# Kronecker experts, down half: one 64x128 product for two neighbouring tokens, table slices on ScalarE, six banks for the down gathers

**Profile.** The page is one execution under the profiler, slowest core; times in us unless marked ns, Lnnn a source line. Parts: engine busy times, 40 slices in busy tenths (PEclk is TensorE's granted clock), DMA queues, the critical chain, the costliest instruction groups (busy, mean ns, idle before and its releaser), DMA issues. The chain is left out here.

```text
span 2507.8 us, 55610 instructions
## 1 busy us (share of the span) xinstructions
PE 2225.1 (89%) x23606; PEld 1287.0 (51%) x23606; DVE 1801.6 (72%) x3049; ACT 1334.5 (53%) x2262; POOL 334.3 (13%) x191
## 2 busy tenths in 40 slices
PE   7999999999999797899999999978989676766765
PEld 4522222222222265477777777767555365656554
DVE  1888888888888066598999999973669656565555
ACT  3477777777777656455455555543222343433332
POOL 4300000000000011300000000000214633342420
PEclk9999999999999999999999999989999898898998
DMA  7453232242210110000000000010011301112110
GB/s 185 128 82 40 27 47 31 27 52 27 30 23 1 33 51 1 34 1 1 1 1 1 1 1 1 1 39 1 1 65 68 118 20 40 50 37 53 36 45 19
DMA packets 83716, 88.94 MB, mean 35 GB/s; under 512 B 18947, under 2 KB 67750, under 8 KB 82342
## 3 DMA queue, kind: packets, MB, share of 16 engines
q1 hardware_dynamic: 83494, 85.79, 15.9%
HBM read 60.19 MB, written 25.17 MB: 34 GB/s over the span
## 5 line engine op out<-in xcount | busy, mean ns | idle before, releaser
L420 DVE TENSOR_REDUCE top<-scores 128x1 f32<-128x1024 f32 x512 | 602.5, 1218 | 110.1 <-PE scores L256 110.0
L403 ACT ACTIVATE XT<-front 128x512 f32<-128x512 f32 x1024 | 552.7, 599 | 154.7 <-PE front L267 142.2
L267 PE MATMUL front<-qs,ks 99*128 99x512 bf16 x1024 | 348.2, 384 | 9.1 <-ACT XT L403 5.0
L256 PE MATMUL scores<-ks,qs 96*128 96x512 bf16 x1024 | 343.1, 382 | 4.9 <-DVE top L420 4.9
L267 PEld LDWEIGHTS front<-qs,ks 99*128 99x128 bf16 x1024 | 97.8, 97 | 326.2 <-ACT XT L403 236.1
L1090 DVE SCALAR_TENSOR_TENSOR both<-both,picks,expd 128x1024 f32<-128x1024 f32 x128 | 161.8, 1274 | 0.0
L1010 ACT ACTIVATE act_t<-pw_e 128x1024 f32<-128x1024 f32 x32 | 32.8, 1026 | 234.3 <-PE pw_e L920 234.3
L256 PEld LDWEIGHTS scores<-ks,qs 96*128 96x128 bf16 x1024 | 100.5, 98 | 100.5 <-DVE top L420 12.1
L1083 DVE TENSOR_TENSOR both<-sim 128x1024 f32<-128x1024 f32 x128 | 150.5, 1218 | 0.0
L981 ACT ACTIVATE expd<-both,shift 128x1024 f32<-128x1024 f32 x128 | 137.8, 1139 | 3.6 <-DVE both L1083 3.2
L784 POOL TENSOR_SCALAR X<-X,rstd_t,shift_t 128x256 f32<-128x256 f32 x32 | 17.4, 561 | 850.4 <-DVE shift_t L690 850.4
(11 more groups left out here) (335 smaller groups left out, 3757.8 us busy)
## 6 DMA issues: line engine op xcount, KB each, us to landing
qs<-q_parts SPq DMA_DIRECT2D x96, 128.0 KB, 6.8
ks<-k_parts SPq DMA_DIRECT2D x96, 128.0 KB, 7.4
hot_d<-kept_xt SPq DMA_DIRECT2D x112, 64.0 KB, 2.0
q_parts<-spare SPq DMA_DIRECT2D x16, 384.0 KB, 3.0
k_parts<-spare SPq DMA_DIRECT2D x16, 384.0 KB, 2.9
X<-in_x SPq DMA_DIRECT2D x8, 512.0 KB, 8.6
kept_x<-Z SPq DMA_DIRECT2D x4, 1024.0 KB, 3.9
kept_xt<-XT SPq DMA_DIRECT2D x8, 512.0 KB, 3.5
```

The source lines that it names most:

```text
L256: mm = pe.matmul(scores[:, slot, half * CH:(half + 1) * CH], qs[0:STACK, u % SLOTS, h, q * P:(q + 1) * P], ks[0:STACK, u % SLOTS, h, half ...
L267: pe.matmul(scores_t[:, n % BANKS, :], ks[0:ROWS, u % SLOTS, h, kb * P:(kb + 1) * P], qs[0:ROWS, u % SLOTS, h, qh * CH:(qh + 1) * CH], sta ...
L403: act.activation(probs[:, t % DEPTH, h, :], scores_t[:, n % BANKS, :], ACT.Exp, scale=float(HD) ** -0.5).then_inc(probs_ready, 1)
L420: dve.tensor_reduce(top[:, n % TOPS:n % TOPS + 1], scores[:, slot, :], AX.X, ALU.max).then_inc(job_read, 1)
```

**Starting point.**

- time, median of 3 runs: 2518.2 us (2516.67 to 2520.31)
- profiled execution: 2509.62 us, span 2507.8 us
- TensorE busy, matmuls: 2225.1 us (89%)
- VectorE, ScalarE, GpSimd busy: 1801.6, 1334.5, 334.3 us
- the Kronecker part: from 1965.58 us to the end

**Computes.**

```python
def kmoe(x_flat, W_router, A, B, scale, bias, d_in1, d_in2, d_out1, d_out2, top_k):
    logits = x_flat @ W_router.T
    vals, idx = jax.lax.top_k(logits, top_k)
    probs = jax.nn.softmax(vals, axis=-1)
    xs = x_flat.reshape(-1, d_in1, d_in2)
    Ag = A[idx]
    Bg = B[idx]
    Y = jnp.einsum('nkoi,nij,nkpj->nkop', Ag, xs, Bg)
    out = jnp.einsum('nkop,nk->nop', Y, probs).reshape(-1, d_out1 * d_out2)
    return out * scale + bias
x_flat = x.reshape(-1, D1 * D2)
h = kmoe(x_flat, W_up, A_up, B_up, scale_up, bias_up, D1, D2, F1, F2, TOP_K)
h = jax.nn.gelu(h, approximate=False)
y = kmoe(h, W_down, A_down, B_down, scale_down, bias_down, F1, F2, D1, D2, TOP_K)
```

**Modification.** In `down`, each first product takes two neighbouring pairs' rows at once: the weights are 64x128 (`h` of two rows), the data 64x128 (`g3` of the same two), and the result fills 128 partitions by 128 columns, of which the two blocks that mix the rows are never read. There are half as many first products. The two partition halves of the input go to two banks, so that a group of 8 pairs takes two banks and the four banks hold two groups. Second products keep their number and shape; they run two groups behind. VectorE's scaling of the output has two instructions of 256 columns for each bank in place of four of 128, and the evicting copies to `tb` keep their sizes.

In the up gathers the table slices are copied by ScalarE, behind its own bank copy, and no more by VectorE. The down gathers go round six PSUM banks in place of four. The order of `ohd`'s columns changes, with two ScalarE copies for three.

```diff
@@ -2030,14 +2030,17 @@
         def up_pair(c, phase, i):
             return (c * 2 + phase) * JOBS // 2 + i // 2
 
+        def down_bank(phase, i):
+            return ((phase - 2) * JOBS + i) % RING
+
         def first_bank(g):
             return g % RING
 
         def second_bank(g):
             return (g // 2 + 2) % (RING // 2) * 2 + g % 2
 
-        def place(g, i):
-            return g % 2 * 4 + g % 4 // 2 * 2 + i
+        def middle_bank(g):
+            return g % 2 * K2
 
         @block.sync
         def _(sp):
@@ -2154,9 +2157,6 @@
 
             pe.sem_inc(kept_act, 2)
             pe.sem_inc(kept_dve, 2)
-
-            def ring_free(g):
-                pe.wait_ge((kept_act, kept_dve)[g % 2], (g - ROOMS) // 2 + 3)
 
             def gather_up(c, phase):
                 pe.wait_ge(ohu_ready, 2 * c + 1 + phase)
@@ -2255,13 +2255,14 @@
                     pe.wait_ge(b_down_landed, 16 * (c + 1))
                 for i in range(0, JOBS, 2):
                     g = gather_number(c, phase, i)
-                    ring_free(g)
-                    ring_free(g + 1)
+                    if (phase - 2) * JOBS + i >= RING:
+                        pe.wait_ge(kept_act, (g - RING) // 2 + 3)
+                        pe.wait_ge(kept_dve, (g - RING) // 2 + 3)
                     for f in range(2):
                         for u in range(2):
                             for r2 in range(2):
                                 half = slice(u * W2, (u + 1) * W2)
-                                mm = pe.matmul(ring[r2 * W2:(r2 + 1) * W2, (g + u) % ROOMS, f * K2 * P:(f + 1) * K2 * P],
+                                mm = pe.matmul(ring[r2 * W2:(r2 + 1) * W2, down_bank(phase, i + u), f * K2 * P:(f + 1) * K2 * P],
                                                down_tables[phase - 2][half, i + f, :],
                                                ohd[half, 3 - phase, r2, :, :].rearrange("p k n -> p (k n)"),
                                                start=True, stop=True)
@@ -2273,40 +2274,39 @@
                 pe.wait_ge(kept_dve, (c * GATHERS + 4 * JOBS) // 2 + 2)
                 pe.wait_ge(blanked, 1)
                 pe.wait_ge(h_kept, 4 * (c + 1))
-                for d in range(DOUBLES + 1):
-                    if d < DOUBLES:
-                        n = c * GROUPS + 2 * d
-                        if n >= ROOMS:
-                            pe.wait_ge(t_act, n - 2)
-                            pe.wait_ge(t_dve, n - 2)
-                        for i in range(G):
-                            for o in range(2):
-                                g = 2 * d + o
-                                pair = i % T.CLASSES * W1 + g // 4 * 8 + place(g, i // T.CLASSES)
-                                for r2 in range(2):
-                                    half, to = slice(r2 * W2, (r2 + 1) * W2), (r2 + o) % 2 * W2
-                                    mm = pe.matmul(ring[to:to + W2, g % ROOMS, i * W2:(i + 1) * W2], h[half, pair, :],
-                                                   g3[half, pair, :], start=True, stop=True)
-                                if i == G - 1:
-                                    mm.then_inc(t_ready, 1)
-                    if d:
-                        for g in (2 * d - 2, 2 * d - 1):
-                            n = c * GROUPS + g
-                            pe.wait_ge(t_act, n + 1)
-                            pe.wait_ge(t_dve, n + 1)
-                            bank = n // 4
-                            if bank >= 2 and g % 4 == 0:
-                                pe.wait_ge(y_kept, bank - 1)
-                            for i in range(2):
-                                for k in range(K2):
-                                    for cl in range(T.CLASSES):
-                                        col = place(g, i) * W2
-                                        mm = pe.matmul(ring[cl * W1:(cl + 1) * W1, ROOMS + bank % 2, col:col + W2],
-                                                       g2[:, cl * W1 + g // 4 * 8 + place(g, i), k * W1:(k + 1) * W1],
-                                                       tb[:, g % ROOMS, i, cl, k, :, :].rearrange("p r s -> p (r s)"),
-                                                       start=(k == 0), stop=(k == K2 - 1), skip_group_check=True)
-                            if g % 4 == 3:
-                                mm.then_inc(y_ready, 1)
+                for g in range(GROUPS + 2):
+                    n = c * GROUPS + g
+                    if g < GROUPS:
+                        if n >= 2:
+                            pe.wait_ge(t_act, n - 1)
+                            pe.wait_ge(t_dve, n - 1)
+                        for cl in range(T.CLASSES):
+                            pair = cl * W1 + 2 * g
+                            for r2 in range(2):
+                                half = slice(r2 * W2, (r2 + 1) * W2)
+                                mm = pe.matmul(ring[:, middle_bank(g) + r2, cl * P:(cl + 1) * P],
+                                               h[half, pair:pair + 2, :].rearrange("p n f -> p (n f)"),
+                                               g3[half, pair:pair + 2, :].rearrange("p n f -> p (n f)"),
+                                               start=True, stop=True)
+                        mm.then_inc(t_ready, 1)
+                    if g >= 2:
+                        g_ = g - 2
+                        if g_ >= GROUPS - 2:
+                            pe.wait_ge(t_act, n - 1)
+                            pe.wait_ge(t_dve, n - 1)
+                        bank = (n - 2) // 4
+                        if bank >= 2 and g_ % 4 == 0:
+                            pe.wait_ge(y_kept, bank - 1)
+                        for r2 in range(2):
+                            for k in range(K2):
+                                for cl in range(T.CLASSES):
+                                    col = (r2 * 4 + g_ % 4) * W2
+                                    mm = pe.matmul(ring[cl * W1:(cl + 1) * W1, ROOMS + bank % 2, col:col + W2],
+                                                   g2[:, r2 * W2 + cl * GROUPS + g_, k * W1:(k + 1) * W1],
+                                                   tb[:, g_ % ROOMS, r2, cl, k, :, :].rearrange("p r s -> p (r s)"),
+                                                   start=(k == 0), stop=(k == K2 - 1), skip_group_check=True)
+                        if g_ % 4 == 3:
+                            mm.then_inc(y_ready, 1)
 
             def turn_back(c):
                 pe.wait_ge(y_kept, (c + 1) * GROUPS // 4)
@@ -2344,11 +2344,27 @@
                         ring[:, g % ROOMS, :].rearrange("p (f n) -> p n f", n=P))
             first = i % 2 * JOBS + i // 2 * 2
             return ((g3, g2)[phase - 2][:, :, :].rearrange("p n (k s) -> p k n s", k=K2)[:, :, :, first:first + 2],
-                    ring[:, g % ROOMS, :].rearrange("p (s k n) -> p k n s", k=K2, n=P))
+                    ring[:, down_bank(phase, i), :].rearrange("p (s k n) -> p k n s", k=K2, n=P))
+
+        def middle_of(g):
+            return ring[:, middle_bank(g):middle_bank(g) + 2, :].rearrange("p b (c o k s) -> p (b c) o k s", o=2, k=K2, s=W1)
 
         @block.scalar
         def _(act):
+            def take_slices(c, phase, i):
+                if i >= JOBS:
+                    phase, i = phase + 1, i - JOBS
+                if phase == 2:
+                    return
+                if c and phase and i < 2:
+                    act.wait_ge(a_up_landed, 16 * c)
+                act.copy(slices[:, i // 2 % 2, :, :],
+                                up_tables[phase][:, i // 2 * PER_BANK:(i // 2 + 1) * PER_BANK, :]).then_inc(slices_ready, 1)
+
             def gather(c, phase):
+                if phase == 0:
+                    take_slices(c, 0, 0)
+                    take_slices(c, 0, 2)
                 if c == 0 and phase == 1:
                     act.wait_ge(spilled, 16 * SPILLS)
                 for i in range(0, JOBS, 2):
@@ -2356,6 +2372,9 @@
                     act.wait_ge(gathered, g + 1)
                     dst, src = gather_into(phase, g, i)
                     act.copy(dst, src).then_inc(kept_act, 1)
+                    if phase < 2:
+                        act.wait_ge(gathered, g + 2)
+                        take_slices(c, phase, i + 4)
 
             def up(c):
                 for g in range(0, GROUPS, 2):
@@ -2387,20 +2406,17 @@
                 act.wait_ge(gap_ready, c + 3)
                 act.activation(gate_d[:, :, :], gap_d[:, :, :], ACT.Sigmoid).then_inc(gate_ready, 1)
                 act.wait_ge(hot_d_turned, 2 * c + 2)
-                kept = ohd[:, 0, :, :, :].rearrange("p r k (m o i) -> p r k m o i", o=2, i=4)
-                got = pr[:, 0, :].rearrange("p (r k m o i) -> p r k m o i", r=2, k=K2, o=2, i=4)
-                act.copy(kept[:, :, :, :, 0, :].rearrange("p r k m i -> p (r k) m i"),
-                         got[:, :, :, :, 0, :].rearrange("p r k m i -> p (r k) m i"))
```

(53 more changed lines are left out.)

**Predicted.** The down products were taken as bound by TensorE's instruction rate, the up gathers as waiting for VectorE's slice copies. 20 + 12 + 5 + 2 = 39 us, less a little for overlaps, gave 2518.2 - 37 = 2481 us, 8 in 10 between 2468 and 2500.

**Effect.** The edit saved 1.3% of the run time.

The changed kernel took 2485.49 us (median of 4 runs, 2481.39 to 2488.4) against 2518.38 us for the kernel before (2516.67 to 2520.31): a ratio of 0.9868, 95% interval 0.9851 to 0.9885, 32.9 us less. A second series on another chip gave 2481.29 against 2520.75 us, ratio 0.9844 (0.9828 to 0.986).

A forecast was written before the change was run, and what follows sets the result against it.

The forecast's parts named there:

- the direction: Whole kernel: faster by over 0.2% with chance 0.93, within 0.2% 0.03, slower 0.04.
- the rate of instructions: Down products: TensorE gets an instruction about every 14 ns; 96 matmuls for a double group need 2.66 us, against 3.54 us.
- 58 ns for an instruction: Down products: a 64x128 first product costs half of a full 128x128 one's 117 ns; 32 make 1.87 us.
- the feared way to the other side: Down products: the halves don't run side by side, 117 ns each, some 60 us lost, about 2540 us; slower had chance 0.04.
- the 2.97 of the sum: Down products: TensorE's own need for a double group, 1.87 us of first products with 1.10 us of second ones.
- the term of 20 us: Down products: 0.6 to 0.8 us less for each of 32 double groups, say 20 us, all on the path.
- The slices and the earlier start: Up gathers: some ten held slice copies go, 12 us; each chunk's first gather no longer waits behind VectorE's scaling, about 5 us.
- VectorE's layer norm, as forecast: Up gathers: of the 38.0 us wait for VectorE's slice copies, the rest, behind the layer norm, stays.
- The six banks: Down gathers: six banks take away some of the wait for copies, 3 us at most; 2 us in the sum.

**Why the prediction was right.**

The time was forecast at 2481 us in a range of 2468 to 2500 and came out at 2485.5 and 2481.3; the direction and the main mechanisms held. The sizes of two terms were off, the wide products' too high and the banks' too low. That the total came so near is partly luck, for these two errors cancel.

**The main cause** is that three stages of the Kronecker part became shorter. The down products lost the gaps in which TensorE waited for its own instructions, and with the wide products alone the kernel took 2503.7 us against 2520.4, 14 to 17 us less. Table slices copied by ScalarE are no longer held up while GpSimd works, nor stand behind VectorE's output scaling: with the slices put back on VectorE the changed kernel took 2495.4 us, 10 to 14 us more. Six banks for the down gathers brought 8 to 12 us: four banks alone put back gave 2493.1 against 2481.3 us on one chip, and two kernels with the slices on VectorE that differ in the banks alone took 2503.7 and 2495.4. In the profiles the whole Kronecker part went from 542.2 to 513.3 and 511.0 us.

**The down products were bound by the rate of instructions.** That was read from gaps called issue in straight code, and from 3.54 us that pass for some 128 matmuls and their loads (the trace has 127). It held. The kernel before with half the first products, each of 64x64 weights against 128 columns, leaves TensorE's own work for a double group almost as it was. It took 2489.4 us, 29 us less by the ratio, and a gap came every 126 matmuls wherever they fell in the code. From gap to gap passed 3.57 and 3.85 us, though the gaps themselves were 0.49 and 0.74 us there and 1.10 and 1.24 before the change: a block of instructions takes its time, whatever work is in it, up to that time. The Trainium skill, "Runtime: NRT & Kernel Launch", section "Instruction fetch mechanics", says that each engine's instructions come in blocks of 256. The trace comes near it: 126 or 127 matmuls with as many loads, 252 to 254 recorded instructions, lie between gaps. The same section has the cost of crossing a block as mostly hidden; here it isn't, as the gaps of 1.10 and 1.24 us before the change show.

**The wide product was expected at 58 ns for an instruction and took 68.** The estimate was half of a full-width product's 117 ns. The two halves did run side by side, so the feared way to the other side (117 ns, some 2540 us) did not come. But 16 instructions take 1.09 us, which is 68 ns. For two groups the engine then needs 3.35 us, not the 2.97 of the sum, and with the wide products alone the down products went from 121.7 us to 112.3 and not to about 102. So the term of 20 us was worth some 9 us in the profiles and 14 to 17 us in the kernel's time; a part of that difference is that the profiled execution before was 8.8 us under its median. The width took back a part of what the lower count gave: the kernel with half the first products, whose weights are half as wide, had 100 us there.

**The slices and the earlier start** were put at 12 + 5 us. The profiles show 13.2 us in the up gathers and 5.1 us in the start of the next gather, and the kernel's time 10 to 14. This term was sized rightly to within the spread of the runs. The held copies took mostly 1.3 to 1.9 us against 0.21 while GpSimd spread rows, and ScalarE's took 0.30 us in the same place. The Trainium skill, "SBUF — State Buffer", section "SBUF: two separate sides", says that a VectorE instruction in a two-port mode and a GpSimd instruction exclude each other for a whole instruction, and that ScalarE never waits for another engine there. The trace agrees that VectorE is held and ScalarE isn't. It doesn't show that the hold lasts a whole GpSimd instruction: GpSimd's two took 7.67 us together, from 2102.32 on, and the VectorE copies of that stretch took 1.30, 0.21, 1.80 and 0.21 us. The 19.7 us that the up gathers still wait is VectorE's layer norm, as forecast.

**The six banks were the step that failed: "3 us at most".** That bound was a guess; no row was worked out for it. The trace of before already held the answer, in the starts of TensorE's weight loads in chunk 1's down gathers:

```profile
2191.13 0.67 PEld L2264 LDWEIGHTS ring_s<-ohd,down_table 64*64 64x64 f32 x16 [0.48 <-ACT Z L2358]
...
2192.00 0.67 PEld L2264 LDWEIGHTS ring_s<-ohd,down_table 64*64 64x64 f32 x16 [0.20 <-ACT Z L2358]
...
2193.14 0.67 PEld L2264 LDWEIGHTS ring_s<-ohd,down_table 64*64 64x64 f32 x16 [0.48 <-ACT Z L2358]
```

With four banks a round of 16 instructions alternated between 0.87 and 1.14 us, because each start waited for a bank's copy of 0.6 to 0.7 us and the steps around it; with six it takes 0.87 us, TensorE's own pace. Eight rounds for each of two phases and four chunks are 64 rounds, times 0.14 us some 9 us, and the kernel's time moved by 8.3 and 11.8 us. The down gathers of a chunk took 18.0 to 18.5 us before in chunks 1 to 3 and 16.4 to 16.6 after.

**What I had left out** is the up products. They took 122.3 us in the profile of before and 129.6 and 130.8 in the two of after. A part of this is chance of that one execution: two kernels whose up products and up gathers are those of before had 126.5 and 128.7 us (the wide products alone, and half the first products). The first stretch of up products in chunk 3, for one, had a full clock of 1.00 in the profile of before and 0.84, then 0.74, in the first of after. What is left, 1 to 4 us, goes with a longer gap at their start. In chunk 3 it was 2.05 us before and 4.10 after. I took it that the up gather now ends sooner behind the load of the residual rows, so that the second down table's 512 KB and TensorE's next code come on top of that load. That isn't shown: with the wide products alone, the up gathers as before, the gap was 3.74 us. The traces fit another reading better: in chunk 3 the first gap comes after 243 recorded matmuls before and with half the first products (2.05 and 2.35 us), and after 128 or 129 in every kernel with the wide products (3.28 to 4.10 us with the table loaded as before). So it may be where the change puts the border of a block of instructions; no run tests this. The rows of chunk 3, before and after:

```profile
2397.92 3.79 PE L2197 MATMUL ring_s<-X,xb 64*64 64x64 f32 x243 [1.03 <-DVE XT L2482]
2403.76 2.09 PE L2197 MATMUL ring_s<-X,xb 64*64 64x64 f32 x127 [2.05 <-issue]
```

```profile
2372.47 2.10 PE L2197 MATMUL ring_s<-X,xb 64*64 64x64 f32 x129 [1.03 <-DVE XT L2485]
2378.68 3.69 PE L2197 MATMUL ring_s<-X,xb 64*64 64x64 f32 x127 [4.10 <-issue]
```

With the table's transfer issued later the first gap fell to 2.46 us in chunk 3, but in chunk 2 a gap of 3.08 us turned up right behind the moved transfer, and the kernel's 2479.6 us is no clear gain. How many microseconds the change itself costs here stays open.

**What to carry to other kernels.**

When TensorE idles in straight code and the profile names nothing, count the instructions between the gaps. If it is always the same number, fewer instructions help even where each does more work. But measure the larger instruction's cost in its own tile shape, for a half of a full-width product's time was some 15% too low. And where an engine fills banks that two others empty in turn, compare its round with its own work before calling more banks a small thing.

**What the runs showed of the hardware that I had not expected.**

- A 64x128 float32 product against 128 columns, two side by side, took 68 ns for an instruction, against 117 for a full 128x128 one: 1.17 times the half.
- In straight code a gap came every 126 or 127 recorded matmuls and their loads, and the time from gap to gap was mostly 3.3 to 4.1 us whether the work in between took 2.4 or 3.1 us. With some 4.4 us of work there was no gap.
- The first gap behind a 512 KB transfer, in chunks 1 to 3, was 3.1 to 4.2 us long after the change. With the transfer issued later it was 0.8 to 2.5 us, and in one chunk a gap of 3.08 us came behind the moved transfer (issued at 2256.97).
- A VectorE copy of 0.21 us took up to 1.97 us while GpSimd worked, but not every copy: of the four in the same 7.67 us two were held and two weren't.
- Profiled executions of unchanged code differ by several microseconds for a stage: the up products took 122.3 to 128.7 us in three kernels that have their code and the up gathers' as before. Differences of a stage below that need a second profile.
